# VectorE's side-bank steps at the head of each attention unit, and side pieces in other units

### What is the reference?

```python
# hidden (4, 1024, 128): B = 4, S = 1024, D = 128; 16 heads of 8, 4 key/value heads
mod = (silu(c) @ wmod).reshape(4, 6, 1, -1)
sa, ca, ga, sb, cb, gb = ...
h = layernorm(x) * (1 + ca) + sa
# attention:
h = h + global_latent_attn(rmsnorm(h, norm1_w), ...)   # q, k: rope, qk_norm; causal
h = h + local_gqa_attn(rmsnorm(h, norm2_w), ...)       # 0 <= i - j < 32
x = x + ga * h
h = layernorm(x) * (1 + cb) + sb
x = x + gb * ffn(h)            # 2 layers: 8 heads of 64, windows of 64, gelu gate
```

### What does the change do?

VectorE's loop begins each tick with the steps that read the side banks (`evacuate`, `q_lo`, `k_lo`, then the output steps); copies of the sums and masks, which stood first, come after them. The output steps are done by VectorE one tick after their piece on TensorE, where they were done in the same tick. In the tables, pieces change units: `QKV_AT` by up to 3 units earlier, most of `OUT_AT` by 1 to 5 units earlier (four entries later, three the same), the key transposes one unit later against the phase's start in the relaxed phases, and the steps of the last phase are spread wider. The second layernorm (`POST_AT`) starts 4 and 1 units later. The loop has one tick more. No arithmetic is added or taken away.

```diff
 CLOSES = ((2, 5), (3, 7))
 
 LN_AT = (-14, -8, 10, 36)
-QKV_AT = (-10, 2, 27, 52, 77, 102, 128, 156)
-OUT_AT = ((24, 46, 49, 52), (71, 77, 96, 99), (102, 121, 124, 127), (146, 149, 152, 155),
-          (168, 169, 171, 172), (178, 180, 182, 184), (187, 189, 191, 193))
-POST_AT = (173, 185)
-
-RELAXED = dict(square=0, reduce=3, roots=6, scale=7, transpose=10, evacuate=10, project0=13, copy0=14, project1=16, copy1=17,
-               head_square=17, cos=18, head_reduce=20, head_roots=23, sin=21, newton=23, add=22, rotate=26, k_split=27,
-               q_transpose=29, q_hi=30, q_lo=31, k_transpose=32, k_hi=33, k_lo=33)
+QKV_AT = (-10, -1, 25, 50, 75, 100, 125, 153)
+OUT_AT = ((23, 44, 47, 50), (70, 75, 94, 97), (100, 118, 120, 122), (144, 147, 149, 151),
+          (165, 167, 169, 176), (178, 180, 182, 184), (186, 190, 192, 194))
+POST_AT = (177, 186)
+
+RELAXED = dict(square=0, reduce=3, roots=6, scale=7, transpose=10, evacuate=11, project0=13, copy0=14, project1=16, copy1=17,
+               head_square=17, cos=18, head_reduce=20, head_roots=22, sin=21, newton=22, add=22, rotate=26, k_split=27,
+               q_transpose=29, q_hi=30, q_lo=31, k_transpose=33, k_hi=34, k_lo=34)
 FIRST = dict(square=0, reduce=0, roots=1, scale=1, transpose=2, evacuate=2, project0=3, copy0=3, project1=3, copy1=3,
              head_square=4, cos=4, head_reduce=4, sin=5, add=5, head_roots=5, newton=5, rotate=5, k_split=5,
              q_transpose=6, q_hi=6, q_lo=6, k_transpose=6, k_hi=6, k_lo=6)
-LAST = dict(square=0, reduce=1, roots=2, scale=3, transpose=6, evacuate=6, project0=8, copy0=8, project1=10, copy1=10,
-            head_square=10, cos=11, head_reduce=11, sin=12, add=13, head_roots=13, newton=14, rotate=15, k_split=15,
-            q_transpose=18, q_hi=18, q_lo=18, k_transpose=20, k_hi=20, k_lo=20)
+LAST = dict(square=0, reduce=1, roots=2, scale=3, transpose=7, evacuate=8, project0=9, copy0=9, project1=11, copy1=11,
+            head_square=11, cos=12, head_reduce=12, sin=13, add=14, head_roots=14, newton=15, rotate=16, k_split=16,
+            q_transpose=18, q_hi=19, q_lo=20, k_transpose=21, k_hi=22, k_lo=22)
 QKV_STEPS = (FIRST,) + (RELAXED,) * (len(PHASES) - 2) + (LAST,)
 URGENT = (0, len(PHASES) - 1)
 LN_STEPS = (dict(stats=0, roots=1, norm=1, shift=1),) * 2 + (dict(stats=0, roots=2, norm=3, shift=4),) * 2
-POST_STEPS = (dict(gate=0, stats=3, roots=5, norm=6, shift=7, transpose=12, evacuate=12),
+POST_STEPS = (dict(gate=0, stats=3, roots=5, norm=6, shift=7, transpose=11, evacuate=11),
               dict(gate=0, stats=3, roots=5, norm=5, shift=6))
 MODULATE_AT = -8
-FIRST_TICK, LAST_TICK = -14, 196
+FIRST_TICK, LAST_TICK = -14, 197
...
 def out_due(i, n):
-    return [p for p in range(len(OUT_AT)) if OUT_AT[p][i] + ticks_of(OUT_AT[p][i]) - 1 == n]
+    return [p for p in range(len(OUT_AT)) if OUT_AT[p][i] + 1 == n]
...
             for n in range(FIRST_TICK, LAST_TICK):
-                for i in range(2 * HALVES):
-                    if closes[i] + LAG == n:
-                        copy_sums(i)
-                if 0 <= n < n_units and is_masked(n):
-                    dve.wait_ge(exp_done, STEPS * (n + 1))
-                    if phase_of(n) == 1:
-                        rows = local_row(n, DVE_HEAD)
-                        c.did(V.tensor_tensor(rows, rows, keep.local_mask[:, 0:width_of(UNITS[n][2])], ALU.mult), masked)
-                    else:
-                        blocks = causal_blocks(n)
-                        seen = keep.causal_mask[:] if len(blocks.shape) == 3 else keep.causal_mask[:].rearrange(
-                            "p (o b) q -> p o b q", o=1)
-                        c.did(V.tensor_tensor(blocks, blocks, widen(seen, list(blocks.shape)), ALU.mult), masked)
-
+                for p in qkv_due("evacuate", n):
+                    a, b = PHASES[p]
+                    if p:
+                        dve.wait_ge(kt_in_psum, p)
+                    dve.wait_ge(xrt_in_psum, p + 1)
+                    for i in range(2):
+                        c.did(V.tensor_scalar(ht[:, i * BANK:(i + 1) * BANK], side[:, i * BANK:(i + 1) * BANK],
+                                              keep.norm_w[:, a:a + 1], None, ALU.mult), ht_ready)
+                for p in qkv_due("q_lo", n):
+                    dve.wait_ge(hi_ready, 2 * p + 1)
+                    high, mid, low = (part[:, p % 2] for part in q_parts)
+                    c.did(V.tensor_tensor(q_rest, side, high, ALU.subtract), lo_ready)
+                    c.settle()
+                    c.did(V.tensor_copy(mid, q_rest), q_split_ready)
+                    c.settle()
+                    c.did(V.tensor_tensor(low, q_rest, mid, ALU.subtract), q_split_ready)
+                for p in qkv_due("k_lo", n):
+                    dve.wait_ge(kt_in_psum, p + 1)
+                    if p >= 3:
+                        dve.wait_ge(scores_done, STEPS * (last_unit[GROUP * (p - 2) - 1] + 1))
+                    c.did(V.tensor_copy(k_parts[:, p % 3, 1], side_of(p, "k_transpose").bitcast(BF16)[:, S:2 * S]), lo_ready)
                 for i in range(2):
                     for p in out_due(i, n):
                         dve.wait_ge(o_in_psum, 2 * p + i + 1)
...
                     b = PHASES[p][1]
                     dve.wait_ge(wo_in_psum, p + 1)
                     c.did(V.tensor_tensor(h[:, b], h[:, b], side.rearrange("p (t d) -> p t d", t=TILES), ALU.add), h_added)
+                for i in range(2 * HALVES):
+                    if closes[i] + LAG == n:
+                        copy_sums(i)
+                if 0 <= n < n_units and is_masked(n):
+                    dve.wait_ge(exp_done, STEPS * (n + 1))
+                    if phase_of(n) == 1:
+                        rows = local_row(n, DVE_HEAD)
+                        c.did(V.tensor_tensor(rows, rows, keep.local_mask[:, 0:width_of(UNITS[n][2])], ALU.mult), masked)
+                    else:
+                        blocks = causal_blocks(n)
+                        seen = keep.causal_mask[:] if len(blocks.shape) == 3 else keep.causal_mask[:].rearrange(
+                            "p (o b) q -> p o b q", o=1)
+                        c.did(V.tensor_tensor(blocks, blocks, widen(seen, list(blocks.shape)), ALU.mult), masked)
+
                 for b in ln_due("stats", n):
                     dve.wait_ge(x_loaded[b], 16)
                     row_statistics(b)
...
-                for p in qkv_due("evacuate", n):
...
-                for p in qkv_due("q_lo", n):
...
-                for p in qkv_due("k_lo", n):
...
```

### Where does the old version spend its time?

How to read it: one execution, slowest core, us unless ns; L and a number is a source line. 1 busy time by engine, 2 the same in 40 slices (tenths; PEclk the granted TensorE clock), 3 DMA queues, 4 the chain that set the end, 5 groups by cost and what they waited for, 6 DMA issues and landing times.

```text
span 1366.0 us, 36780 instructions
## 1 busy us (share of the span) xinstructions
PE 1174.4 (86%) x15602; PEld 698.7 (51%) x15602; DVE 982.0 (72%) x1573; ACT 821.7 (60%) x1218; POOL 441.3 (32%) x577
## 2 busy tenths in 40 slices
PE   3278798988889778867899999999999999999985
PEld 1223343434434445535566666666666666666652
DVE  5736766748575958679678777877778777877755
ACT  2179787978877555533555556555665556555641
POOL 1203030202013535655553333333433333333410
PEclk8579999999999988999999999999999999999997
DMA  3011312021021332111121011110110110101101
GB/s 98 7 39 42 124 36 78 33 78 32 17 94 34 123 110 95 62 40 24 25 68 26 21 26 26 26 29 22 25 26 22 25 26 22 33 22 25 25 6 62
DMA packets 37330, 59.79 MB, mean 44 GB/s; under 512 B 6416, under 2 KB 12464, under 8 KB 37168
## 3 DMA queue, kind: packets, MB, share of 16 engines
q1 hardware_dynamic: 37168, 57.44, 14.3%
HBM read 22.58 MB, written 16.78 MB: 29 GB/s over the span
## 4 chain that ended last, share of the span: by engine, by line
PE 47%; DVE 5%; issue 2%; ACT 1%; DVEq 0%; ACTq 0%
PE psum L1229 8%; PE psum L1365 7%; PE psum L1318 5%; PE psum L1249 5%; PE psum L1340 4%; PE psum L1304 4%; PE psum L1239 4%; PE psum L1391 3%; DVE ffn_neg_max L1714 2%; PE psum L1289 2%; PE psum L1326 2%; PE psum L1295 1%; ACT ffn_hn L1570 1%; PE psum L1357 1%; PE psum L1261 1%
## 5 line engine op out<-in xcount | busy, mean ns | idle before, releaser
L742 ACT ACTIVATE att_probs<-psum 128x1024 f32<-128x1024 f32 (+2 forms) x384 | 355.7, 992 | 130.2 <-PE psum L586 128.2
L1661 POOL TENSOR_TENSOR ffn_rot<-ffn_rot,ffn_rot_sin 128x512 f32<-128x512 f32 x128 | 160.3, 1274 | 382.1 <-DVE ffn_rot L1692 382.1
L630 PE MATMUL psum<-att_probs,att_v 128*32 128x256 f32 (+3 forms) x3712 | 206.3, 350 | 3.2 <-DVE tail_space L830 2.7
L586 PE MATMUL psum<-att_q_stack,att_k_parts 64*128 64x512 bf16 (+4 forms) x1280 | 143.7, 298 | 50.1 <-ACT att_probs L742 29.9
L869 DVE TENSOR_TENSOR att_probs<-att_probs,att_causal_mask 128x1024 f32<-128x1024 f32 (+1 forms) x80 | 87.3, 1096 | 98.7 <-ACT att_probs L742 98.4
L630 PEld LDWEIGHTS psum<-att_probs,att_v 128*32 128x32 f32 x3712 | 97.2, 112 | 70.7 <-issue 42.5
L586 PEld LDWEIGHTS psum<-att_q_stack,att_k_parts 64*128 64x128 bf16 x1280 | 44.1, 95 | 153.4 <-ACT att_probs L742 93.5
L1543 ACT ACTIVATE ffn_max_t<-psum 68x128 bf16<-68x128 bf16 x64 | 17.5, 273 | 151.3 <-PE psum L1277 151.2
L489 POOL TENSOR_TENSOR att_probs<-att_probs,att_local_mask 128x480 f32<-128x480 f32 (+1 forms) x48 | 66.6, 1396 | 110.9 <-ACT att_probs L742 110.9
L1550 ACT ACTIVATE ffn_probs<-psum 128x1024 f32<-128x1024 f32 x64 | 65.7, 1027 | 59.1 <-PE psum L1304 59.1
L1512 ACT ACTIVATE ffn_sq<-psum 128x512 f32<-128x512 f32 x128 | 75.3, 595 | 26.1 <-PE psum L1229 26.0
(11 more groups left out here) (217 smaller groups left out, 2412.7 us busy)
## 6 DMA issues: line engine op xcount, KB each, us to landing
ffn_v_back<-ffn_v SPq DMA_DIRECT2D x120, 130.0 KB, 2.4
att_q_stack<-q_rows SPq DMA_DIRECT2D x28, 512.0 KB, 3.6
q_rows<-att_q_high SPq DMA_DIRECT2D x21, 256.0 KB, 3.9
q_rows<-att_q_mid SPq DMA_DIRECT2D x21, 256.0 KB, 3.9
q_rows<-att_q_low SPq DMA_DIRECT2D x14, 256.0 KB, 3.7
xres<-in_hidden SPq DMA_DIRECT2D x4, 512.0 KB, 4.3
out<-ffn_qk_t SPq DMA_DIRECT2D x3, 512.0 KB, 3.2
att_q_stack<-att_q_high SPq DMA_DIRECT2D x24, 32.0 KB, 2.0
```

Of the source, the lines that this page charges most:

```text
L586: ins = T.matmul(psum[:, banks[i] + at:banks[i] + at + width], k_parts[rows, p % 3, j, kt * P:(kt + 1) * P], q_stack[rows, turn % 2, j, q0 ...
L630: ins = T.matmul(psum[32 * g:32 * g + V_PAD, (4 + cc) * BANK + lo - cc * BANK: (4 + cc) * BANK + hi - cc * BANK], v[:, p % 4, kt, g, shift ...
L742: act.activation(probs[:, n % E_BUFS, 2 * j:2 * j + 2, 0:width], ps2((step % 2) * 2).rearrange("p (h c) -> p h c", h=2)[:, :, 0:width], AC ...
L1661: steps.did(pool.tensor_tensor(out, out, halves(k.rot_sin[:, n % 2, :])[:, :, 1 - half, :], ALU.add), g["added"] if half else None)
```

### What were the times without the change?

| | |
|---|---|
| median of 3 runs | 1369.89 us (1368.52 to 1377.05) |
| the profiled execution | 1367.77 us, span 1366.0 us |
| PE (TensorE) busy | 1174.4 us, 86% |
| DVE (VectorE) busy | 982.0 us, 72% |
| ACT (ScalarE) busy | 821.7 us, 60% |
| POOL (GpSimd) busy | 441.3 us, 32% |

### What happened to the run time?

Change in run time: -0.3%.

The kernel after takes 1370.53 us (median of 20 runs, 1365.58 to 1373.23), the kernel before 1374.73 us (20 runs, 1367.08 to 1377.54): ratio 0.997, 95% interval 0.9958 to 0.9981. It is faster by 0.3%, where 1% was forecast. Before the change 3 runs had given 1369.89 us, the figure from which the prediction counted.

The account below looks back on a forecast made before the run. In attention ScalarE and TensorE were taken to alternate, with TensorE's waits for VectorE starving ScalarE. Of 30.0 us of waits, 16 + 7 = 23 us go and 9 us return, net 14 us: 1356 us, range 1343 to 1371 us.

Parts of the forecast that it names:

- 23 us of TensorE's waits: Attention, 120 to 600 us: of 30.0 us of TensorE's waits for VectorE, 16 + 7 = 23 us should go.
- 9 us come back: Attention: taken off the 23 us for masks behind the split, ScalarE's load and one more loop tick, net 14 us.
- 16.3 us of waits before the key transposes: TensorE, 120 to 600 us: nearly all of these waits should go.
- the stall at 217 us: Global phases: query split's last VectorE step takes 1.23 us, key transposes come later, ScalarE idles 1.91 us for scores.
- Half of the other 13.7 us of waits: TensorE before other transposes (7.9 us) and output projection (5.8 us): about half goes, 7 us; local dense dependent chains stay.
- masks behind the split: VectorE in attention: a mask now waits behind a split of about 3 us, part of the 9 us.
- ScalarE's load: Global phases: ScalarE, already busy 83%, takes only part of TensorE's gain; part of the 9 us.
- the added tick of the loop: End of the loop: one more tick, up to 3 us by a local unit's length; part of the 9 us.
- The strongest way to the other side: Masks and sum copies delay value matmuls; later output steps lengthen attention's end by three 3 us units: 1380 us.

### Why was the prediction right in its direction and too large in its size?

**The main cause.** The prediction let 23 us of TensorE's waits go and 9 us come back, 14 us in all, for 1356 us, counted from 1369.89 us; measured are 1370.53 us, 4 us under the 1374.73 us of before. The change is worth so little because one of its parts takes back what the others bring. VectorE's new order alone, with all tables as before, gave 1354.4 us against 1374.25 us, 20 us less by the medians and 14 us by the measured ratio of 0.9899; all of the change but the tick of the output steps gave 1350.96 us; with VectorE's output steps one tick after their piece on TensorE, as in the change, it is 1370.53 us, 19.6 us more. With the old tables the same tick cost 14.5 us (1354.4 to 1368.85 us). So it is the delay itself and not the units into which pieces were put.

**The 16.3 us of waits before the key transposes go: right in amount; the stall was read at the wrong step.** They are down to 0.4 us. The prediction gave two reasons, VectorE's side-bank steps ahead of the mask and the key transposes one unit later. Each does much of it: the order alone left 4.6 us, the extra unit alone, in four phases, 6.5 us. But the extra unit alone was hardly worth time (1369.11 us, 5 us less by the medians, ratio 0.9982 with an interval that reaches 1.0), since the pieces behind the key transposes then waited for the key copies, up to 3.0 us. The prediction put the stall at 217 us down to the last step of the query split. In the kernel before, TensorE had waited ahead of that step, for the first one, which stood behind a mask:

```profile
213.94 1.21 DVE L869 TENSOR_TENSOR att_probs<-att_probs,att_causal_mask 128x1024 f32<-128x1024 f32 x1
...
216.39 0.85 PE L681 MATMUL psum<-ident_bf,att_ht 128*128 128x128 bf16 x8 [2.67 <-issue]
```

**Half of the other 13.7 us of waits should go: wrong.** This is the step that failed. The waits for normalised sums and for the copy ahead of the projection grew from 13.7 to 23.7 us (12.2 + 7.7 + 3.8). The prediction took the output steps as merely moved ahead of the mask; the other half of the diff, by which VectorE does them one tick later, it named only as a risk to the end of attention. The head of a tick is early only if the tick before is done, and VectorE's ticks often end late: one copy started at 522.03 us, behind a rotation and a key split that had run since 515.89 us, and TensorE waited 7.7 us for it. In the same tick the copy goes ahead of that work, and with that alone put back the same waits came to 4.9 + 2.2 = 7.1 us, about the half that was forecast. Another 8.0 us of waits for copies of sums are not the delay's: 6.6 us of them stayed without it.

**9 us come back: too small, and not for the reasons named.** The prediction counted masks behind the split, ScalarE's load and the added tick of the loop (3 us for a local unit, where its own 173 us for 50 units are 3.5 us). Masks behind the split can't cost much: the kernel with them, and all else as before, took 1354.4 us. With the output steps in the same tick the last exponential of attention started at 567.7 us, against 587.9 us with the change and 588.5 us before. Of these 20.8 us against before, 7.4 us were there already where the global phases end (the first exponential of a local unit starts at 421.7 us, before at 429.1 us), so ScalarE's load in the global phases didn't stop the gain, though how much it held back no run tells. What came back was 14.5 to 19.6 us, the price of the delay.

**The clock was not in the sum at all.** Behind TensorE's longest waits the granted clock stood at half, 1.2 GHz: after 7.7 us without work it was 0.50 for the next 5.70 us, in which TensorE was busy all the time, and eight matmuls of the projection took 2.05 us behind a wait of 3.05 us and 1.13 us where there was none. Over attention, TensorE was idle 77.9 us with the delay and 64.9 us without, and busy 417.09 us against 410.07 us: of the 20 us, about 13 are waiting and 7 are the slower clock. The Trainium skill says the same in "TensorE: Matmul & The Clock Gate", section "What's actually happening": half rate is the state to which an idle array falls back, and activity lifts it. The rows of these waits agree.

**The strongest way to the other side** had named masks and copies held up behind side pieces, and the later output steps, the latter as three units more at the end of attention. The later output steps were what mattered, but all through attention and not at its end, where the last exponential started no later than before (587.9 against 588.5 us). Copies of sums did make TensorE wait (8.0 us in two waits), yet moving the piece that met the longer one, and the projection's, to a later unit brought 0.8 us (1369.7 us): 8.5 us of waits went and 7.9 us came elsewhere.

**What stays open.** The new tables give or take 3.4 us, which these runs do not tell from nothing. How the gain of the new order divides among the steps that it moves was not tried. That a halved clock follows from the wait before it is read from the order in time in the traces and from the same matmuls with and without a wait; no run kept TensorE busy through a wait to try it alone. Nor does each such wait bring it: the same eight matmuls of a local projection ran behind a wait of 2.99 us at full clock in the kernel before (the first line below) and at a granted clock of 0.50 in the kernel with only the key transposes moved (the second).

```profile
593.64 1.13 PE L703 MATMUL psum<-tail_space 128*128 128x128 f32 x8 [2.99 <-DVE tail_space L880]
```

```profile
590.07 2.05 PE L704 MATMUL psum<-tail_space 128*128 128x128 f32 x8 [2.99 <-DVE tail_space L881]
```

### What carries over to other kernels?

When engines run fixed programs over shared ticks, the place of a step within the tick and the tick itself are one decision: moving a step "to the head of the next tick" puts it behind everything that a late engine still owes from this one. Price each part of such a change by itself, by asking what stands directly ahead of the step on its own engine; here one line cost 19.6 us in a change that brought 4 us. Count a wait of TensorE with the half clock that can follow it, and don't chase single waits by moving pieces while the engine they wait for stays late: the next piece meets it.

### What did the runs show of the hardware?

One and the same program falls into different executions by its clock. In 19 runs of the kernel before on one chip the quickest took 1367.28 us at a mean granted clock of 0.953 and the slowest 1376.28 us at 0.943; that spread of 9 us is twice what the change brings. The Trainium skill ("TensorE: Matmul & The Clock Gate", section "What's actually happening") names a cause that would fit: the monitor's windows run freely and do not start with the kernel, so the same program may meet them otherwise each time; no run here shows the windows themselves.

VectorE kept strictly to its order: the copy at 522.03 us did not pass the six instructions ahead of it, though the transposes that it reads had run at 513.01 us, for 0.66 us. The Trainium skill ("TensorE: Matmul & The Clock Gate", section "Architectural detail: the array is 16× 32×32, not 1× 128×128") states that VectorE's queue is strictly first in, first out, and this trace agrees.
